# A graph attention kernel: one gather of k and v per group of edges, a new order on SyncE, 128-row gathers

### Which function is being tuned?

```python
h = relu(layernorm(x))
q, k, v = h @ Wq, h @ Wk, h @ Wv                      # (6250, 4 heads, 64)
e = einsum('ehd,ehd->eh', k[src], q[dst]) / 16        # 200000 edges
a = softmax of e over the edges of one dst            # segment max, exp, segment sum
rst = layernorm(segment_sum(v[src] * a, dst) + h)
hid = rst @ W1 + b1; hid = where(hid > 0, hid, alpha * hid)
x = x + layernorm(rst + hid @ W2 + b2)
h = relu(layernorm(x)); xt = h @ weight               # second layer
al = softmax(leaky_relu(alpha_l[src] + alpha_r[dst])) # per edge, over heads; the first 6250 are used
out = x + (sum over heads of al * xt[dst[:6250]])     # broadcast to all heads
```

### What was edited?

The edge indices stay in SBUF for all groups (`c.source`), and GpSimd gathers k and v once for each of the 391 groups, into the six buffers in turn, in a loop that is unrolled. Before it fills a buffer again it waits until the last step of the group that was in it has its products (`done_row`, read into a register). Steps find their buffer and group in a packed word, so VectorE and ScalarE address `kv` by register; before, the buffer was fixed in the code. GpSimd itself waits for the landing of a group and passes it on by one semaphore (`kv_landed`). SyncE's loads and stores of a turn are put in another order. In the schedule phase a few small operations compute the new words. The gathers of the node and output phases take 128 rows instead of 124. The padding window of `acc` and `q` is gone.

```diff
@sync, edge phase
-                if new:
-                    ea = groups(sp, i)
-                    for h in range(2):
...
-                        sp.dma_start(meta[:, u, :], T.meta_tab[...]).then_inc(meta_in[u], 16)
-                        wait(sp, hot_w_ready, s - NN + 1)
-                        sp.dma_start(nodes[:, u % NN, :], T.dst_pad[...].partition_broadcast(P))
                 if old:
                     window = windows(sp, i - 4)
-                for h in range(2):
-                    if old:
-                        store of part_tab (waits for acc_ready)
-                    if new:
-                        load of flags
+                    store(0)
+                if new:
+                    ea = groups(sp, load(sp, i))
+                    load_code(0)
+                    load_code(1)
+                    load_nodes(0)
+                if old:
+                    store(1)
+                if new:
+                    load_flags(0)
+                    load_flags(1)
+                    load_nodes(1)

@gpsimd, edge phase
-            def body(i, m, k):
-                for h in range(2):
-                    s, u = 2 * i + h, 2 * m + h
-                    pool.wait_ge(meta_in[u], 16 * (k + 1))
-                    wait(pool, pv_ready, s - U + 1)
+            def landed(u, k):
+                pool.wait_ge(kv_in[u], 64 * (k + 1))
+                pool.sem_inc(kv_landed, 1)
+            def body(e, u, k):
+                if e >= U:
+                    steps = pool.value_load(c.done_row[0:1, e - U:e - U + 1], min_val=1, max_val=NS)
+                    pool.wait_ge(pv_ready, steps)
                     pool.sem_inc(gather_begins, 1)
-                    for g in range(G):
-                        pool.indirect_dma_start(out=kv[:, u % U, g, :], ..., ap=meta[:, u, g:g + 1])
-            loop(pool, NP, body)
+                for g in range(G):
+                    if g == G - 1 and e >= 1:
+                        landed((u - 1) % U, k if u else k - 1)
+                    pool.indirect_dma_start(out=kv[:, u, g, :], ..., ap=c.source[:, e, g:g + 1])
+            for e in range(NG):
+                body(e, e % U, e // U)

@vector: multiply
-                v.wait_ge(kv_in[u % U], 64 * (turn6 + 1))
-                nc.vector.tensor_tensor(prod[:, :, :], kv[:, u % U, :, 0:F], qe[h], ALU.mult)
+                v.wait_ge(kv_landed, group + 1)
+                nc.vector.tensor_tensor(prod[:, :, :], kv[:, bass.ds(buffer, 1), :, 0:F]..., qe[h], ALU.mult)

@scalar: products (16 for each step)
-                        o = nc.scalar.activation(pv[:, b, g, h, 0:D], kv[:, u % U, g, F + h * D:F + (h + 1) * D], ACT.Copy,
+                        o = nc.scalar.activation(pv[:, b, g, h, 0:D],
+                                                 kv[:, bass.ds(buffer, 1), g, F + h * D:F + (h + 1) * D]..., ACT.Copy,

node and output phases
-    c.edge_src = take([R, NT], i32)
-    c.edge_dst = take([R, NT], i32)
+    c.edge_src = take([P, NT], i32)
+    c.edge_dst = take([P, NT], i32)
-    c.xg = take([R, NT, F + H])
+    c.xg = take([P, NT, F + H])
-    al = carve(T.arena, at, [R, NT, H]); at += NT * H
+    al = carve(T.arena, at, [P, NT, H]); at += NT * H
```

More of the change, by code:

```diff
@@ L18 @@
 EG = G * P
-SHIFT_G, SHIFT_W = 9, 6
+SHIFT_G, SHIFT_W, SHIFT_U = 9, 6, 3
 R = P - G
@@ L25 @@
 TAIL = N - (NT - 1) * R
-NTE = NT + 1
 NG = -(-E // EG)
@@ L93, in gnn_kernel @@
     flag_tab = nc.dram_tensor("flag_tab", (NROW, P), fp32, kind="Internal").ap()
-    meta_tab = nc.dram_tensor("meta_tab", (P, NG * 2 * G), fp32, kind="Internal").ap()
+    code_tab = nc.dram_tensor("code_tab", (P, NG * G), fp32, kind="Internal").ap()
     part_tab = nc.dram_tensor("part_tab", (NE, H * W), fp32, kind="Internal").ap()
@@ L101, in gnn_kernel @@
     T.kv_tab, T.h_tab, T.xt_tab, T.al_tab = kv_tab, h_tab, xt_tab, al_tab
-    T.dst_pad, T.flag_tab, T.meta_tab, T.part_tab = dst_pad, flag_tab, meta_tab, part_tab
+    T.dst_pad, T.flag_tab, T.code_tab, T.part_tab = dst_pad, flag_tab, code_tab, part_tab
     with ExitStack() as ctx:
@@ L116, in keep @@
             return carve(T.arena, at - size, shape, dt)
-        c.acc = keep([P, NTE * H * W])
+        c.acc = keep([P, NT * H * W])
         c.ident = keep([P, P])
@@ L124, in gnn_kernel @@
         c.window_row = keep([1, NP], i32)
-        c.iota = keep([P, EG])
+        c.done_row = keep([1, NG], i32)
+        c.source = keep([P, NG, G], i32)
+        c.iota = keep([P, P])
         c.part = keep([P, 1])
         c.in_rows = keep([P, 1])
-        c.peaks = keep([2 * G * H, NP, 2])
-        c.codes = keep([2 * G, NP, 2])
+        strip = keep([2 * G * H + 2 * G, NP, 2])
+        c.peaks, c.codes = strip[0:2 * G * H], strip[2 * G * H:2 * G * H + 2 * G]
         c.base = at
-        c.q = carve(T.arena, TOP - NTE * F, [P, NTE, F])
+        c.q = carve(T.arena, TOP - NT * F, [P, NT, F])
         T.c = c
@@ L155, in schedule_phase @@
     code = carve(T.arena, at, [P, NCH, P]); at += NCH * P
-    meta = carve(T.arena, at, [P, NCH * P // G, 2 * G]); at += NCH * P * 2
-    meta_i = meta.bitcast(i32)
-    last = carve(T.arena, at, [NT, NG, 2 * G]); at += NG * 2 * G
+    by_group = carve(T.arena, at, [P, NG, G]); at += NG * G
+    last = carve(T.arena, at, [NT, NG, G]); at += NG * G
+    iota = carve(T.arena, at, [P, EG]); at += EG
+    passed = carve(T.arena, at, [NT, NG]); at += NG
+    done_f = carve(T.arena, at, [1, NG]); at += NG
+    slot_f = carve(T.arena, at, [1, NS]); at += NS
     less = carve(T.arena, at, [NT, NG]); at += NG
@@ L169, in schedule_phase @@
     pack_f = carve(T.arena, at, [1, NP]); at += NP
-    c.stats = carve(T.arena, TOP - NTE * F - NT * 6, [P, NT, 6])
-    assert at <= TOP - NTE * F - NT * 6, at
-    iota_row = c.iota[:, 0:P]
+    c.stats = carve(T.arena, TOP - NT * F - NT * 6, [P, NT, 6])
+    assert at <= TOP - NT * F - NT * 6, at
+    iota_row = iota[:, 0:P]
     X = c.acc[:, 0:NT * F].rearrange("p (t f) -> p t f", f=F)
@@ L213, in _ @@
             sp.wait_ge(meta_built, 2 * NCH)
-            sp.dma_start(T.meta_tab[:, :], meta[:, 0:NG, :].rearrange("p a b -> p (a b)")).then_inc(meta_out, 16)
+            sp.dma_start(T.code_tab[:, :], by_group[:, :, :].rearrange("p a b -> p (a b)")).then_inc(meta_out, 16)
             sp.wait_ge(meta_out, 16)
-            sp.dma_start(last[:, :, :].rearrange("p a b -> p (a b)"), T.meta_tab[P - 1:P, :].broadcast_to([NT, NG * 2 * G])).then_inc(last_in, 16)
+            sp.dma_start(last[:, :, :].rearrange("p a b -> p (a b)"), T.code_tab[P - 1:P, :].broadcast_to([NT, NG * G])).then_inc(last_in, 16)
             sp.wait_ge(padded_out, 32)
@@ L234, in _ @@
         def _(pool):
-            nc.gpsimd.iota(c.iota[:, :], pattern=[[1, EG]], base=0, channel_multiplier=0,
+            nc.gpsimd.iota(iota[:, :], pattern=[[1, EG]], base=0, channel_multiplier=0,
                            allow_small_or_imprecise_dtypes=True).then_inc(iotas, 1)
@@ L241, in _ @@
             pool.wait_ge(q_clear, 1)
-            nc.gpsimd.memset(c.q[:, NT, :], 0.0).then_inc(q_clear, 1)
+            nc.gpsimd.iota(c.iota[:, :], pattern=[[1, P]], base=0, channel_multiplier=0,
+                           allow_small_or_imprecise_dtypes=True).then_inc(q_clear, 1)
         @block.vector
@@ L291, in _ @@
                 v.wait_ge(transposed, k + 1)
[L292 to L295, removed]
+                rows = slice(k * P // G, min((k + 1) * P // G, NG))
+                bank = ps[:, k % 2, 0:2 * P].rearrange("p (w a t) -> p w a t", w=2, t=G)[:, :, 0:rows.stop - rows.start]
+                nc.vector.tensor_copy(c.source[:, rows, :], bank[:, 0]).then_inc(meta_built, 1)
+                nc.vector.tensor_copy(by_group[:, rows, :], bank[:, 1]).then_inc(meta_built, 1)
             for k in range(LOADS):
@@ L305, in _ @@
             v.wait_ge(last_in, 16)
-            link(nc.vector.tensor_scalar(less[:, :], last[:, :, 2 * G - 1], limit[0:NT, 0:1], None, ALU.is_lt))
+            link(nc.vector.tensor_scalar(less[:, :], last[:, :, G - 1], limit[0:NT, 0:1], None, ALU.is_lt))
             link(nc.vector.tensor_reduce(turn[0:NT, :], less[:, :], AX, ALU.add))
+            link(nc.vector.tensor_scalar(passed[:, :], iota[0:NT, 0:NG], turn[0:NT, 0:1], None, ALU.is_ge))
             link(nc.vector.tensor_scalar(turn[0:NT, :], turn[0:NT, :], part[0:NT, 0:1], 1.0, ALU.add, ALU.add))
-            nc.vector.tensor_scalar(reach[:, :], c.iota[0:NT, 0:NS], turn[0:NT, 0:1], None, ALU.is_ge).then_inc(reached, 1)
+            nc.vector.tensor_scalar(reach[:, :], iota[0:NT, 0:NS], turn[0:NT, 0:1], None, ALU.is_ge).then_inc(reached, 1)
             v.wait_ge(nt_counted, 1)
+            link(nc.vector.scalar_tensor_tensor(done_f[:, :], iota[0:1, 0:NG], 1.0, ps[0:1, 3, 0:NG], ALU.add, ALU.add))
+            link(nc.vector.tensor_copy(c.done_row[0:1, :], done_f[:, :]))
             link(nc.vector.tensor_copy(nt_f[:, 0:NS], ps[:, 2, 0:NS]))
@@ L314, in _ @@
```

(113 more changed lines are left out.)

15 lines of the change are left out of this document (7 added, 8 removed).

### Where does the old version spend its time?

One profiled execution on the slowest core, in us unless ns is written; L12 is line 12 of the kernel. 1 busy time (PEld: TensorE's weight loads), 2 busy tenths in 40 slices (PEclk: granted clock), 3 DMA queues, 4 the chain that ended last, 5 costly groups with the idle time before them and its releaser, 6 DMA issues. The chain is left out here.

```text
span 3466.9 us, 67578 instructions
## 1 busy us (share of the span) xinstructions
PE 2602.0 (75%) x11254; PEld 1972.5 (57%) x11255; DVE 2578.7 (74%) x4888; ACT 2274.4 (66%) x9423; POOL 1902.6 (55%) x1884
## 2 busy tenths in 40 slices
PE   2977777777777777777777777777777387899960
PEld 1545555555555555555555555555554266788850
DVE  7347777777777777777777777777786777788865
ACT  0337777777777777777777878777786005577740
POOL 1037767777767777767777777777673001500017
PEclk9999999999999999999999999999998558999985
DMA  6457777777777777777777777777775503511113
GB/s 154 136 164 225 228 214 218 224 217 219 218 215 218 215 216 224 216 217 222 218 220 216 220 219 229 222 214 215 206 224 126 76 26 52 104 45 44 45 27 76
DMA packets 381007, 605.35 MB, mean 175 GB/s; under 512 B 138710, under 2 KB 259412, under 8 KB 380776
## 3 DMA queue, kind: packets, MB, share of 16 engines
q0 software_dynamic: 150416, 470.42, 46.1%
q1 hardware_dynamic: 224139, 127.98, 14.9%
q10 hardware_dynamic: 6400, 6.40, 0.8%
HBM read 560.72 MB, written 43.72 MB: 174 GB/s over the span
## 5 line engine op out<-in xcount | busy, mean ns | idle before, releaser
L617 POOL DMA_INDIRECT arena<-kv_tab,arena x1768 | 1735.0, 981 | 692.0 <-issue 487.9
L711 ACT ACTIVATE arena<-arena 128x64 f32<-128x64 f32 x7072 | 1735.1, 333 | 7.2
L749 PE MATMUL psum<-arena 128*128 (+1 forms) x3536 | 968.5, 421 | 196.9 <-DVE arena L641 147.6
L749 PEld LDWEIGHTS psum<-arena 128*128 128x128 f32 x3536 | 689.1, 205 | 350.6 <-issue 250.4
L757 PE MATMUL psum<-arena 128*128 128x260 f32 x3536 | 848.0, 388 | 25.1 <-ACT arena L711 24.8
L757 PEld LDWEIGHTS psum<-arena 128*128 128x128 f32 x3536 | 657.0, 190 | 179.5 <-issue 69.1
L645 DVE TENSOR_REDUCE arena<-arena 128x16 f32<-128x1024 f32 x442 | 537.4, 1216 | 7.6
L641 DVE TENSOR_TENSOR arena<-arena,psum 128x1024 f32<-128x1024 f32 x442 | 533.6, 1207 | 11.4 <-DMA arena<-kv_tab,arena 11.4
L698 DVE SCALAR_TENSOR_TENSOR arena<-arena,psum 128x260 f32 x221 | 107.1, 485 | 531.8 <-DMA part_tab<-arena 431.8
L729 ACT ACTIVATE arena<-psum 128x32 f32<-128x32 f32 x221 | 50.3, 228 | 521.5 <-PE psum L780 521.4
L773 PE MATMUL psum<-arena 128*40 128x128 f32 x221 | 60.0, 271 | 334.7 <-DVE arena L645 334.5
(11 more groups left out here) (201 smaller groups left out, 2249.6 us busy)
## 6 DMA issues: line engine op xcount, KB each, us to landing
arena<-dst_pad SPq DMA_DIRECT2D x442, 128.0 KB
arena<-kv_tab,arena POOLq DMA_INDIRECT x1768
kv_tab<-arena SPq DMA_DIRECT2D x51, 224.0 KB
arena<-meta_tab SPq DMA_DIRECT2D x442, 4.0 KB, 2.9
arena<-flag_tab SPq DMA_DIRECT2D x442, 8.0 KB
part_tab<-arena SPq DMA_DIRECT2D x442, 4.1 KB
xt_tab<-arena SPq DMA_DIRECT2D x1, 6422.8 KB, 72.9
xt_tab<-arena SPq DMA_DIRECT2D x51, 125.9 KB
```

The costliest lines, as they stand in the source:

```text
L617: pool.indirect_dma_start(out=kv[:, u % U, g, :], out_offset=None, in_=T.kv_tab[:, :], in_offset=bass.IndirectOffsetOnAxis(ap=meta[:, u, g ...
L711: o = nc.scalar.activation(pv[:, b, g, h, 0:D], kv[:, u % U, g, F + h * D:F + (h + 1) * D], ACT.Copy, scale=pv[:, b, g, h, D:W])
L749: o = nc.tensor.matmul(qe[h][:, g, :], hot_w[:, h, g * P:(g + 1) * P], qw, start=True, stop=True)
```

### How long did it take before?

| what | value |
|---|---|
| median of three runs | 3451.4 us |
| profiled execution | 3468.69 us, its span 3466.9 us |
| busy: PE, DVE, ACT, POOL | 2602.0, 2578.7, 2274.4, 1902.6 us |
| a stretch of the edge phase, 330 to 2640 us: PE, DVE, ACT, POOL busy | 1788.04, 1776.75, 1814.68, 1656.36 of 2310 us |
| the same stretch: granted clock, DMA share | 0.96, 0.75 |
| output phase, the last 166.9 us: POOL, DVE busy | 77.08, 92.70 us |
| DMA moved | 605.35 MB, of it 470.42 MB by the gathers' queue |

### What did the forecast say?

The edge phase was taken to bound the kernel: 221 turns of 10.98 us, about 2425 of 3451 us. Turns of 9.4 us save about 340 us and the last gathers 20, giving 3090 us, range 3000 to 3260.

### What happened to the run time?

Change in run time: +1.4%.

The changed kernel takes 3501.32 us (median of four runs, 3500.65 to 3502.84) against 3454.66 us of the kernel before, measured beside it: ratio 1.0136, interval 1.0113 to 1.016. It is 1.4% slower; faster by a tenth was forecast. The kernel before was measured again beside each set of runs and came out at 3454.66, 3480.13 and 3461.62 us, so runs are compared by their ratio to it.

A forecast was written before the change was run, and what follows sets the result against it.

The forecast's parts named there:

- The wait for the store: Edge phase, VectorE: idle 2.0 us a turn for a store of partial rows; issued about 2.5 us earlier, the wait nearly vanishes.
- GpSimd's eight gathers a turn: Edge phase, GpSimd: at 1.26 us a gather, eight take 10.1 us a turn, which alone would keep most of the gain back.
- One set of gathers for each group: Edge phase: 1564 gathers for 391 groups, GpSimd 8.9 us a turn; turn falls from 10.98 to 9.4 us, saving about 340 us.
- The strongest way to a slower kernel: Edge phase, ScalarE: 32 products each pay 0.1 us for addresses, 11.9 us a turn, about 3640 us; chance of slower 0.07.
- 128-row gathers at the end: Kernel's end: 51 gathers of 124 rows fall from 1511 to 981 ns each with 128 rows; 27 us, counted as 20.

### Why was the prediction wrong?

The main cause of the measured time: the change made the code of two loops longer, and ScalarE and VectorE stall while they fetch it again each time a loop returns to its start. With register addresses a body of six turns grew from 279 to 519 instructions on ScalarE and from 237 to 327 on VectorE. The instruction queue's packets rose from 37 to 478, and 200 of the 433 in the edge phase's loops came in the one turn of six that holds the return. Each of 35 returns made two turns slow, 14.0 and 11.5 us among turns of 10.2. In the second of them TensorE, idle during the stall, was granted a lower clock: 0.75 of full speed on average in the one followed through the trace, where the queries of one step took 3.78 us in place of 1.99. With both loops written out as straight code, which also drops the operations on the loops' counters and changes nothing else, the edge phase fell from 2411.0 to 2278.4 us and the kernel from 1.0136 to 0.9689 of the time before. Without the stalls the edge phase is thus 125 us shorter than before (2403.2); the stalls cost 133, and 8 were lost.

The Trainium skill, "Runtime: NRT & Kernel Launch", section "Instruction fetch mechanics", says that a taken branch to code outside a window of two pages, 512 instructions in all, makes the engine wait for a fetch, and that straight code is fetched ahead mostly unseen. The trace agrees for ScalarE's 519 and for the straight code (271 packets and no stall). VectorE's 327 are under that figure and stalled all the same (79.8 us over 27 returns between 600 and 2400 us); why is open.

The rest of the loss came from the node phase: 31 us more there, against 10 won in the output phase. With the node phase's gathers put back alone the kernel still took 1.0042 of the time before.

Point by point:

- The wait for the store, 2.0 us a turn, would vanish. Right: 334.9 us between 600 and 2400 us became none, the store following its accumulation by 0.9 us in place of 3.2 (2.2 us earlier where 2.5 was said; the accumulation had ended at 1508.09, not 1508.06). The new order put alone into the kernel before gave 3337.14 us, ratio 0.9594, a better time than the whole change gave with its stalls removed (0.9689).
- GpSimd's eight gathers a turn, 10.1 us, would then set the pace. Right: with the order alone VectorE waited 230.9 us for gathers, and a turn took 10.3 us.
- One set of gathers for each group would bring the turn from 10.98 to 9.4 us, by GpSimd's 8.9 and ScalarE's 8.7 us of work, and save 340 us (the difference is 1.58 us, taken as 1.55). This step failed: the turn took 11.0 us with the stalls and 10.36 without. The sum had no term for code, which cost 133 us, and it took the largest sum of one engine, plus a little, for the floor, which was about 215 us too low. The floor was a chain: VectorE's product of the even step, TensorE's queries (2.0 us), its sums of the odd step (1.9 us), VectorE's accumulation, and VectorE's work up to the next product. With 1564 gathers and straight code the turn stayed at 10.36 us, no better than 10.30 with 1768; VectorE waited 1.35 us (236.6 over 175) in every turn for those sums. With the sums moved ahead of the queries it took 9.7 us. So sharing the gathers was worth nothing until that chain was cut; the cut brought 144 us. It was not tried with eight gathers a turn.
- The strongest way to a slower kernel was put as 0.1 us of address arithmetic on each of ScalarE's 32 products a turn, 3.2 us. A product measured 334 ns against 333, and only the first product after the exp starts 0.27 us later, so no such cost shows. The addresses cost by the number of instructions in the loop, and the forecast counted none.
- 128-row gathers at the end would give 20 to 27 us. Mis-sized: 1511 ns became 1269, not 981, and the output phase won 10.4 us. The 981 ns were those of gathers of 2 KB rows, these have rows of 16 bytes; why they take longer no run shows. The same edit to the 51 gathers of the node phase was left out of the sum. They take 966 in place of 1303 ns, and while they run SyncE's issues stretch to 16.3 us; with these gathers alone put back at 124 rows the node phase fell from 463.6 to 428.3 us and the kernel by 0.94%.

### What carries over to other kernels?

Before a loop's operands get register addresses, count the instructions of its body, and look at the instruction queue's packets after: many more of them and a slow turn at each return mean that the loop's code is fetched again, even where every operation takes as long as before. Where two engines stall together, mend both before judging. A wait that is taken away gives back only what the next chain leaves; find that chain by following the wait's neighbours round a turn, not by the largest busy sum.

### What did the runs show of the hardware?

- A loop body of 279 instructions on ScalarE and one of 237 on VectorE were not fetched again (37 packets in the whole run); 519 and 327 were. Where the edge between them lies no run shows.
- A stalled return made ScalarE's exp 4.9 us late (128.4 us over 26 waits) and VectorE's scan 2.9 us (79.0 over 27) when each was the only one; they overlap when both fetch. The granted clock from 600 to 2400 us was 0.96 with the stalls and 0.99 without.
- A gather of 128 rows of 1040 bytes holds GpSimd 966 ns, one of 124 rows 1303 ns. The 51 gathers of 128 rows go in 2448 packets, those of 124 rows in 7344. Those of 128 rows land later, at a median of 12.7 us after issue (8.6 with the 124 rows put back, 6.5 in the kernel before), and SyncE's plain DMAs, on a queue of their own, are held at their issue for up to 16.3 us meanwhile (5.9 with 124 rows).
